# A two-layer LoRA kernel on 8 cores: first transfers in another order, the down rows of A turned inside the second layer

## The chip, the cores and the metric

The kernel runs on the 8 cores of one Trainium2 chip. Every core works on its own 8 of the 64 sequences (256 tokens) and has its own copy of the weights; the cores exchange nothing. The metric is the device time of the slowest core in microseconds, as the median of several executions. The profile shows one execution, on its slowest core unless another core is named.

## What is computed

Cut to what matters, with `ids0` and `ids1` one adapter number for each sequence:

```python
# layer 0: a linear layer with bias and a low-rank adapter of rank 16
x1 = x + (x @ W0.T + bias + (x @ A0[ids0].T) @ B0[ids0].T)
# layer 1: a gated feed-forward block, three adapters of rank 16, SCALE = 0.5
gate = x1 @ Wg.T + SCALE * (x1 @ Ag[ids1].T) @ Bg[ids1].T
up   = x1 @ Wu.T + SCALE * (x1 @ Au[ids1].T) @ Bu[ids1].T
act  = silu(gate) * up                        # F = 1376 columns, padded to 11 blocks of 128
out  = x1 + act @ Wd.T + SCALE * (act @ Ad[ids1].T) @ Bd[ids1].T
```

Everything is float32 with 512 columns in and out.

## The kernel before, in words

**Number format.** Each float32 operand is split into a high part (a cast to fp32r on ScalarE, ACT) and a low part (raw minus high on VectorE, DVE). A product is three matmuls: low times high, high times low, high times high. So every weight block costs a transfer, an ACT cast, a DVE subtraction, and then matmuls on TensorE (PE). The helpers are pairs: `w0_split`/`w0_rest` for layer 0, `wgu_split`/`wgu_rest` for gate and up, `ad_split`/`ad_rest` for the rows of A of the down projection, `bgu_split`/`bgu_rest` for B of gate and up, `agu_split`/`agu_rest`, `x_split`/`x_rest`, `t_split`/`t_rest`.

**Order.** Nothing is scheduled by a planner. Each engine's program is written out by hand and runs strictly in that order; engines meet at semaphores. An instruction that waits holds up all that stands behind it on its engine.

**Transfers.** There are three queues. SP (L192 to L206) issues the rows of adapter numbers, W0 (its first quarter in two halves, `w0_first`, then three quarters `w0`), the mask, and then 33 pieces of 256 KB of the feed-forward weights (`ffn`), in the order g0, u0, g1, u1, d0, g2, u2, d1, g3, u3, d2, ... (g gate, u up, d down, with the block's number). ACT (L243, L244) issues x in three parts and then `const` (identity and bias). POOL (L217) issues six gathers of adapter rows, once DVE has computed the row numbers: a0, a_gu, b0, a_d, b_first (B of blocks 0 to 3), and b_rest (B of blocks 4 to 10 and of the down projection, 1.18 MB). After each gather a tiny memset (`tick`, L221) raises the semaphore `gathered`; SP waits for it ahead of W0's last two quarters (1) and ahead of the pieces 0, 2, 4 and 7 of `ffn` (2, 4, 5, 6). b_rest itself is issued when g1 has landed, so piece 7 (d1) and all that follow wait on SP until then.

**Layer 0 on PE.** W0 times x, quarter by quarter (`w0_tiles`), with the transposes of a0 (L661), the product with the identity that adds x, and the rank product x A0 between them; the transposes of a_gu (L591); two of the four output rows of the last quarter (`w0_rows`); then the transposes of the down rows of A (`ad_transposes`, L596, blocks 0 to 3 and 4 to 7), and the B0 products `b_rows` with the other `w0_rows` between them; last the transposes of blocks 8 to 10. DVE masks the rank product into t (L458), t is split by `t_split(1)`/`t_rest(1)`, b0 by the casts at L316 and the subtraction that follows it.

**Layer 1 on PE.** Block 0 of gate and up ("gu0", written out) needs both splits of g0 and u0 and x1, whose parts ACT (L325) and DVE (L467) make from layer 0's banks. Then gate of block 1, the rank product x1 A_gu, up of block 1, block 2, the three B products `gu_ranks(0)` to `gu_ranks(2)`, and `gu_weights(3, 0)`. From there a steady loop follows: gate, up and ranks of a block, then the down products of the block two before. `gu_weights(3, 0)` waits for `h_raw` of block 0 (L417), because it writes into the bank of PSUM that block 0 used: silu of block 0 on ACT (L285) and the product on DVE have to be done. On ACT silu of block 0 stands behind `wd_split(0)`, `wgu_split(3, 0)` and `wgu_split(3, 1)`. The transposes of the down rows of A land in the three banks of gate and up (`adT_bank`), which are free until block 0, 1 and 2 begin.

Of the kernel before, what the change touches and what calls it, by code (L numbers as in the profile page):

```python
# [24 lines left out]
P = 128  # L25
# [10 lines left out]
J = -(-F // P)  # L36
SCALE = 0.5
X_CUTS = ((0, 1), (1, 2), (2, KT))
# [10 lines left out]
def lora_ffn_program(nc, t, outT):  # L49
    ctx = ExitStack()  # L50
    with ctx:  # L51
        def sb(name, shape, dt=F32):
            return ctx.enter_context(nc.sbuf_tensor(name, shape, dt))
# [28 lines left out]
        zeros = sb("zeros", [P, 1])  # L82
        tick = sb("tick", [P, 6])
        ident = sb("ident", [P, P], F32R)
# [33 lines left out]
        aguT_bank = gu_bank[1:3]  # L118
        adT_bank = gu_bank
        last_rank_bank = gu_bank[J % GURING]  # L120
# [65 lines left out]
        @block.sync  # L186
        def _(sp):

            def load_w0(k):
                sp.dma_start(w0_raw[:, k, :], t["w0"][k - 1]).then_inc(w0_in[k], 16)  # L190

            sp.dma_start(rows_sb[:], t["rows"]).then_inc(rows_in, 16)  # L192
            sp.dma_start(w0_raw[:, 0, HALVES[0]], t["w0_first"][0]).then_inc(w0_first_in[0], 16)
            sp.dma_start(w0_raw[:, 0, HALVES[1]], t["w0_first"][1]).then_inc(w0_first_in[1], 16)
            load_w0(1)
            sp.wait_ge(gathered, 1)
            load_w0(2)
            load_w0(3)
            sp.dma_start(mask_sb, t["mask"]).then_inc(mask_in, 16)

            pieces = [(j, s, arrived[j]) for j in range(J) for s, arrived in enumerate((gate_in, up_in, wd_in))]
            pieces.sort(key=lambda piece: piece[0] + 2 * (piece[1] == 2))
            for n, (j, s, arrived) in enumerate(pieces):
                if n in (0, 2, 4, 7):
                    sp.wait_ge(gathered, {0: 2, 2: 4, 4: 5, 7: 6}[n])
                sp.dma_start(ffn_raw[:, j, s], t["ffn"][j, s]).then_inc(arrived, 16)  # L206
            for tiles in OUT_CUTS:
                for m in range(*tiles):
                    sp.wait_ge((out_even_ready, out_odd_ready)[m % 2], m // 2 + 1)
                sp.dma_start(outT[:, slice(*tiles), :], out_sb[:, slice(*tiles), :]).then_inc(out_done, 16)  # L210
            sp.wait_ge(out_done, 16 * len(OUT_CUTS))

        @block.gpsimd
        def _(pool):
            def gather(dst, arrived, table, rows):

                nc.gpsimd.indirect_dma_start(dst, None, table, bass.IndirectOffsetOnAxis(rows.bitcast(U32), 0)  # L217
                                             ).then_inc(arrived, 16)

            def issued(n):  # L220
                nc.gpsimd.memset(tick[:, n:n + 1], 0.0).then_inc(gathered, 1)  # L221

            ids0, ids1 = rows_sb[:, 0, 0:1], rows_sb[:, 0, 1:2]
            cut = BGU_FIRST * 2 * P
            pool.wait_ge(row_ready, 1)
            gather(a0_raw[:], a0_in, t["a0"], ids0)
            issued(0)
            gather(a_raw[:, 0:2 * H], agu_in, t["a_gu"], ids1)
            issued(1)
            gather(b0_raw[:], b0_in, t["b0"], ids0)  # L230
            issued(2)
            gather(a_raw[:, 2 * H:], ad_in, t["a_d"], ids1)
            issued(3)
            gather(b_raw[:, 0:cut], b_in[0], t["b_first"], ids1)
            issued(4)
            pool.wait_ge(gate_in[1], 16)
            gather(b_raw[:, cut:], b_in[1], t["b_rest"], ids1)
            issued(5)

        @block.scalar  # L240
        def _(act):
            for i, cut in enumerate(X_CUTS):
                act.dma_start(x_raw[:, slice(*cut)], t[f"x{i}"]).then_inc(x_in[i], 16)  # L243
            act.dma_start(const_sb[:], t["const"]).then_inc(const_in, 16)  # L244
            act.wait_ge(zeroed, 1)
            nc.scalar.activation(silu_sb[0][:, 0:1], zeros[:], ACT.Silu)

            def w0_split(k):
# [49 lines left out]
            def x_split(i):  # L298
                own = slice(*X_CUTS[i])
                act.wait_ge(x_in[i], 16)  # L300
                nc.scalar.copy(x_hi[:, own], x_raw[:, own]).then_inc(x_hi_ready, 1)  # L301

            for half, own in enumerate(HALVES):
                act.wait_ge(w0_first_in[half], 16)
                nc.scalar.copy(w0_tile(0)[0][:, own], w0_raw[:, 0, own]).then_inc(w0_hi_ready, 1)  # L305
                x_split(half)
            w0_split(1)
            x_split(2)
            act.wait_ge(const_in, 16)
# [3 lines left out]
            nc.scalar.copy(a0T_hi[:].rearrange("p k c -> p (k c)"), a0T_bank[:]).then_inc(a0T_hi_ready, 1)  # L313
            w0_split(3)
            act.wait_ge(b0_in, 16)
            nc.scalar.copy(bw_hi[:], b0_raw[:]).then_inc(bw_hi_ready, 1)  # L316
            t_split(1)
            agu_split(0)
            agu_split(1)
            wgu_split(0, 0)  # L320
            ad_split(0)
            wgu_split(0, 1)
# [5 lines left out]

            ad_split(1)
            ad_split(2)  # L330
            wgu_split(1, 0)
            wgu_split(1, 1)
            ad_split(3)
            ad_split(4)
            bgu_split(0)
            wgu_split(2, 0)
            act.wait_ge(rankgu_done, 1)
            parts = rank_bank[:].rearrange("p (q part n) -> p q part n", q=NQ, part=2)
            nc.scalar.copy(ranklo_sb[:], parts[:, :, 1]).then_inc(ranklo_ready, 1)
            wgu_split(2, 1)  # L340
            bgu_split(1)
            for s in range(2):
                act.wait_ge(tgu_raw_ready, s + 1)
                nc.scalar.copy(tgu_hi[:, s], tgu_raw[:, s]).then_inc(tgu_hi_ready, 1)
            bgu_split(2)
            wd_split(0)
            wgu_split(3, 0)
# [33 lines left out]
        def _(dve):  # L381
# [60 lines left out]
            for half, own in enumerate(HALVES):  # L442
                dve.wait_ge(w0_hi_ready, half + 1)
                hi, lo = w0_tile(0)
                rest(lo[:, own], w0_raw[:, 0, own], hi[:, own]).then_inc(w0_lo_ready, 1)
                x_rest(half)
            w0_rest(1)
            x_rest(2)
            w0_rest(2)
# [3 lines left out]
            w0_rest(3)  # L453
            dve.wait_ge(bw_hi_ready, 1)
            rest(bw_lo[:], b0_raw[:], bw_hi[:]).then_inc(bw_lo_ready, 1)
            dve.wait_ge(rank0_done, 1)
            dve.wait_ge(mask_in, 16)
            nc.vector.tensor_tensor(t_raw[:], rank_bank[:, 0:TOK], mask_sb, ALU.mult).then_inc(t_raw_ready, 1)  # L458
            t_rest(1)
            agu_rest(0)  # L460
            agu_rest(1)
            wgu_rest(0, 0)
            ad_rest(0)
            wgu_rest(0, 1)
# [6 lines left out]

            ad_rest(1)
            ad_rest(2)
            wgu_rest(1, 0)
            wgu_rest(1, 1)
            ad_rest(3)
            ad_rest(4)
            bgu_rest(0)
            wgu_rest(2, 0)
            dve.wait_ge(ranklo_ready, 1)  # L480
            parts = rank_bank[:].rearrange("p (q part n) -> p q part n", q=NQ, part=2)
            nc.vector.tensor_tensor(ranksum_sb[:], parts[:, :, 0], ranklo_sb[:], ALU.add).then_inc(ranksum_ready, 1)
            dve.wait_ge(ranksum_ready, 1)
            dve.wait_ge(zeroed, 2)
            for s in range(2):
# [6 lines left out]
                last.then_inc(tgu_raw_ready, 1)  # L492
            wgu_rest(2, 1)
            for s in range(2):
                dve.wait_ge(tgu_hi_ready, s + 1)
                rest(tgu_lo[:, s], tgu_raw[:, s], tgu_hi[:, s]).then_inc(tgu_lo_ready, 1)
            bgu_rest(1)
            bgu_rest(2)
            wgu_rest(3, 0)

# [44 lines left out]
        def _(pe):  # L545
# [137 lines left out]
            w0_rows(KT - 1, 1)  # L683
            pe.wait_ge(ad_in, 16)
            ad_transposes(0, 4)
            pe.wait_ge(agu_lo_ready, 1)
            ad_transposes(4, 8)
            pe.wait_ge(bw_lo_ready, 1)
# [6 lines left out]
            b_rows(3, l0_done)  # L695
            pe.wait_ge(agu_lo_ready, 2)
            ad_transposes(8, J)


            pe.wait_ge(ad_lo_ready, 1)  # L700
            pe.wait_ge(wgu_lo_ready, 2)
# [5 lines left out]
            last.then_inc(wgu_used, 2)  # L707
            pe.wait_ge(ad_lo_ready, 3)
            gu_weights(1, 0)

            for k in range(KT):
                for q in range(NQ):
# [4 lines left out]
                              stop=(k == KT - 1 and q == NQ - 1))  # L717
            last.then_inc(rankgu_done, 1)
            gu_weights(1, 1)
            pe.wait_ge(ad_lo_ready, 5)  # L720
            gu_weights(2, 0)
            gu_weights(2, 1)
            pe.wait_ge(tgu_lo_ready, 2)
            for j in range(3):
# [88 lines left out]
```

## Time and profile before

| | us |
|---|---|
| median of 3 runs (91.11 to 91.39) | 91.17 |
| the profiled execution | 90.28 |
| its span on the slowest core (core 1; the others 87.9 to 88.5) | 88.7 |
| PE busy of the span | 77.5 (87%) |
| DVE busy | 51.8 (58%) |
| ACT busy | 44.6 (50%) |
| moved by DMA | 14.54 MB |

The span runs from a core's first to its last instruction; the profiled execution's own time lies 1.6 us above the longest span. The three timed runs lie about 0.9 us above the profiled execution. Times inside the trace are counted from the start of the span.

The page's second part, the span in 40 slices of 2.2 us (each digit is the busy share in tenths), shows three stretches: a start in which DMA is full and PE waits, a middle in which both are full, and from slice 25 on a PE that is full alone:

```profile
PE   0007999959999999799999999999999999999970
DVE  2022555476995395899999919868292421625330
ACT  0633624387890575768977728274470503433140
DMA  0779999999529789999999920000000000000014
```

### The profile page before, as it was taken

The page shows a single profiled execution, that of the slowest core. Times are in us where ns is not written, and L with a number is a line of the kernel's source. Part 1 is how long each engine was busy: PE and PEld are TensorE (multiplying, and loading weights), DVE is VectorE, ACT ScalarE, POOL GpSimd, SP SyncE. Part 2 cuts the span into 40 slices and gives each one's busy share as a digit, 9 for nine tenths or more (in the row PEclk, how much of TensorE's full clock was granted, in tenths as well). Part 3 has the DMA queues.
Part 4 walks back from the last instruction along what each step waited for, and adds up shares of the span by engine and source line. Part 5 has one row for each costly group of instructions (what it writes and reads, how often), then busy time and mean ns, then how long its engine had stood idle before and what let it go on. Part 6 is the DMA issues. An engine that isn't in the chain of part 4 may idle for free.

```text
span 88.7 us, 1974 instructions; the slowest of 8 cores (87.9 to 88.7 us)
## 1 busy us (share of the span) xinstructions
PE 77.5 (87%) x619; PEld 76.3 (86%) x619; DVE 51.8 (58%) x109; ACT 44.6 (50%) x101; POOL 6.7 (8%) x16
## 2 busy tenths in 40 slices
PE   0007999959999999799999999999999999999970
PEld 0006899959999999699999999999999999999960
DVE  2022555476995395899999919868292421625330
ACT  0633624387890575768977728274470503433140
POOL 0098600000400000000000000000000000000000
DMA  0779999999529789999999920000000000000014
GB/s 1 159 203 285 218 336 288 296 303 369 211 74 337 201 269 302 362 305 315 296 349 343 368 107 4 0 0 7 0 4 0 0 0 0 0 7 0 0 68 168
DMA packets 7513, 14.54 MB, mean 164 GB/s; under 512 B 976, under 2 KB 2000, under 8 KB 7376
## 3 DMA queue, kind: packets, MB, share of 16 engines
q1 hardware_dynamic: 6192, 10.36, 36.7%
q0 software_dynamic: 736, 3.47, 12.5%
q10 hardware_dynamic: 576, 0.59, 2.9%
q8 instruction: 5, 0.08, 0.4%
q14 instruction: 4, 0.03, 0.1%
HBM read 13.90 MB, written 0.52 MB: 163 GB/s over the span
## 4 chain that ended last, share of the span: by engine, by line
PE 56%; DMA 28%; POOL 5%; issue 4%; POOLq 1%; DVE 1%; ACT 1%; SPq 0%; DVEq 0%; ACTq 0%
PE gu_bank L547 34%; DMA ffn_raw<-ffn_dram 25%; PE out_bank L547 20%; POOL a_raw L217 3%; DMA rows_sb<-rows_dram 3%; PE rank_bank L547 2%; POOLq L51 1%; POOL b_raw L217 1%; ACT wgu_hi L258 1%; POOL tick L221 1%; DVE x_raw L541 1%; DVE h_raw L417 0%; ACT silu_sb L285 0%; SPq L206 0%; DVE rows_sb L433 0%
## 5 line engine op out<-in xcount | busy, mean ns | idle before, releaser
L547 PE MATMUL gu_bank<-x_parts,wgu_hi 128*128 128x256 f32 x176 | 25.3, 284 | 0.5 <-DVE h_raw L417 0.5
L547 PEld LDWEIGHTS gu_bank<-x_parts,wgu_hi 128*128 128x128 f32 x176 | 23.0, 192 | 0.7 <-issue 0.7
L547 PE MATMUL out_bank<-h_parts,wd_hi 128*128 128x256 f32 x88 | 16.4, 283 | 0.0
L384 DVE TENSOR_TENSOR wgu_lo<-ffn_raw,wgu_hi 128x512 fp32r<-128x512 f32 x22 | 15.1, 689 | 2.0 <-ACT wgu_hi L258 1.3
L547 PE MATMUL gu_bank<-x_parts,wgu_lo 128*128 128x256 f32 x88 | 15.2, 284 | 0.0
L258 ACT CAST wgu_hi<-ffn_raw 128x512 fp32r<-128x512 f32 x22 | 13.6, 622 | 1.2 <-DMA ffn_raw<-ffn_dram 1.1
L547 PEld LDWEIGHTS out_bank<-h_parts,wd_hi 128*128 128x128 f32 x88 | 13.7, 192 | 0.0
L547 PEld LDWEIGHTS gu_bank<-x_parts,wgu_lo 128*128 128x128 f32 x88 | 12.6, 192 | 0.0
L547 PE MATMUL out_bank<-h_parts,wd_lo 128*128 128x256 f32 x44 | 12.5, 283 | 0.0
L417 DVE TENSOR_TENSOR h_raw<-gu_bank,silu_sb 128x256 f32<-128x256 f32 x11 | 4.6, 422 | 11.6 <-ACT silu_sb L285 11.6
L285 ACT ACTIVATE silu_sb<-gu_bank 128x256 f32<-128x256 f32 x11 | 4.2, 381 | 13.7 <-PE gu_bank L547 13.7
L547 PE MATMUL out_bank<-x_hi,wgu_hi 128*128 128x256 f32 x16 | 4.5, 374 | 7.0 <-ACT x_hi L301 6.5
L547 PEld LDWEIGHTS out_bank<-x_hi,wgu_hi 128*128 128x128 f32 x16 | 3.2, 254 | 7.5 <-issue 7.5
L547 PEld LDWEIGHTS out_bank<-h_parts,wd_lo 128*128 128x128 f32 x44 | 8.4, 192 | 0.0
L384 DVE TENSOR_TENSOR wd_lo<-ffn_raw,wd_hi 128x512 fp32r<-128x512 f32 x11 | 7.5, 686 | 0.8 <-ACT wd_hi L270 0.8
L291 ACT CAST h_parts<-h_raw 128x256 fp32r<-128x256 f32 x11 | 4.5, 408 | 5.3 <-DVE h_raw L417 5.3
L270 ACT CAST wd_hi<-ffn_raw 128x512 fp32r<-128x512 f32 x11 | 6.8, 618 | 0.4 <-PE out_bank L547 0.3
L384 DVE TENSOR_TENSOR wgu_lo<-w_raw,wgu_hi 128x512 fp32r<-128x512 f32 (+1 forms) x5 | 2.9, 583 | 6.0 <-ACT wgu_hi L305 4.2
L547 PE MATMUL gu_bank<-tgu_hi,bgu_lo 128*128 128x256 f32 x22 | 6.2, 283 | 0.0
L547 PE MATMUL gu_bank<-tgu_lo,bgu_hi 128*128 128x256 f32 x22 | 6.2, 283 | 0.0
L547 PE MATMUL gu_bank<-tgu_hi,bgu_hi 128*128 128x256 f32 x22 | 6.2, 283 | 0.0
L384 DVE TENSOR_TENSOR h_parts<-h_raw,h_parts 128x256 fp32r<-128x256 f32 x11 | 4.7, 425 | 1.6 <-ACT h_parts L291 1.6
(105 smaller groups left out, 117.4 us busy)
## 6 DMA issues: line engine op xcount, KB each, us to landing
ffn_raw<-ffn_dram SPq DMA_DIRECT2D x33, 256.0 KB, 10.5
w_raw<-w_dram SPq DMA_DIRECT2D x3, 256.0 KB, 7.1
x_raw<-x_dram ACTq DMA_DIRECT2D x2, 128.0 KB, 3.4
w_raw<-w_first_dram SPq DMA_DIRECT2D x2, 128.0 KB, 5.0
x_raw<-x_dram ACTq DMA_DIRECT2D x1, 256.0 KB, 6.2
out_dram<-x_raw SPq DMA_DIRECT2D x1, 256.0 KB, 2.3
out_dram<-x_raw SPq DMA_DIRECT2D x2, 128.0 KB, 1.8
mask_sb<-mask_dram SPq DMA_DIRECT2D x1, 128.0 KB, 8.3
```

What stands on the lines that cost most here:

```text
L51: with ctx:
L217: nc.gpsimd.indirect_dma_start(dst, None, table, bass.IndirectOffsetOnAxis(rows.bitcast(U32), 0)).then_inc(arrived, 16)
L221: nc.gpsimd.memset(tick[:, n:n + 1], 0.0).then_inc(gathered, 1)
L258: nc.scalar.copy(wgu_hi[j % WRING][:, s], ffn_raw[:, j, s]).then_inc(wgu_hi_ready, 1)
L270: nc.scalar.copy(wd_hi[j % RING][:], ffn_raw[:, j, 2]).then_inc(wd_hi_ready, 1)
L285: nc.scalar.activation(silu_sb[j % RING][:], gu_tile(j, 0), ACT.Silu).then_inc(silu_ready, 1)
L291: nc.scalar.copy(h_parts[j % RING][:, 0], h_raw[j % RING][:]).then_inc(h_hi_ready, 1)
L384: return nc.vector.tensor_tensor(lo, raw, f32(hi), ALU.subtract)
L417: nc.vector.tensor_tensor(h_raw[j % RING][:], gu_tile(j, 1), silu_sb[j % RING][:], ALU.mult).then_inc(h_raw_ready, 1)
L541: nc.vector.tensor_scalar(out_sb[:, m, :], out_tile(m), bias_sb[:, m:m + 1], None, ALU.add).then_inc(out_odd_ready, 1)
L547: return nc.tensor.matmul(out, w, v, start=start, stop=stop, skip_group_check=True)
```

## The change

Four things change, and nothing that is computed does.

1. **First transfers.** SP issues x's first part instead of the first half of `w0_first`, and takes over x's third part and `const`; ACT issues the first half of `w0_first`, then loads its function table, and issues x's second part after that. The casts and subtractions of x's second part move behind those of W0's second quarter.
2. **Gathers.** b0 goes ahead of a_gu. SP's first piece of `ffn` waits for the third gather instead of the second. b_rest is issued when g0 has landed instead of g1, and SP waits for it no longer.
3. **t ahead of b0's parts.** On ACT `t_split(1)`, on DVE the mask product and `t_rest(1)`, stand ahead of the split of b0.
4. **The down rows of A.** The 11 transposes leave layer 0: blocks 0 to 3 go behind gu0, blocks 4 to 7 behind the rank product, blocks 8 to 10 behind block 2, directly ahead of `gu_ranks(0)`. They use the bank of block 2 and the rank bank, with new waits for those banks. Their casts and subtractions move with them.

```diff
-        adT_bank = gu_bank
+        adT_bank = [gu_bank[2], gu_bank[2], rank_bank]
...
             sp.dma_start(rows_sb[:], t["rows"]).then_inc(rows_in, 16)
-            sp.dma_start(w0_raw[:, 0, HALVES[0]], t["w0_first"][0]).then_inc(w0_first_in[0], 16)
+            load_x(0)
             sp.dma_start(w0_raw[:, 0, HALVES[1]], t["w0_first"][1]).then_inc(w0_first_in[1], 16)
             load_w0(1)
+            load_x(2)
+            sp.dma_start(const_sb[:], t["const"]).then_inc(const_in, 16)
             sp.wait_ge(gathered, 1)
...
-                if n in (0, 2, 4, 7):
-                    sp.wait_ge(gathered, {0: 2, 2: 4, 4: 5, 7: 6}[n])
+                if n in (0, 2, 4):
+                    sp.wait_ge(gathered, {0: 3, 2: 4, 4: 5}[n])
...
             gather(a0_raw[:], a0_in, t["a0"], ids0)
             issued(0)
+            gather(b0_raw[:], b0_in, t["b0"], ids0)
+            issued(1)
             gather(a_raw[:, 0:2 * H], agu_in, t["a_gu"], ids1)
-            issued(1)
-            gather(b0_raw[:], b0_in, t["b0"], ids0)
             issued(2)
...
-            pool.wait_ge(gate_in[1], 16)
+            pool.wait_ge(gate_in[0], 16)
             gather(b_raw[:, cut:], b_in[1], t["b_rest"], ids1)
-            issued(5)
...
         def _(act):
-            for i, cut in enumerate(X_CUTS):
-                act.dma_start(x_raw[:, slice(*cut)], t[f"x{i}"]).then_inc(x_in[i], 16)
-            act.dma_start(const_sb[:], t["const"]).then_inc(const_in, 16)
+            act.dma_start(w0_raw[:, 0, HALVES[0]], t["w0_first"][0]).then_inc(w0_first_in[0], 16)
             act.wait_ge(zeroed, 1)
             nc.scalar.activation(silu_sb[0][:, 0:1], zeros[:], ACT.Silu)
+            act.dma_start(x_raw[:, slice(*X_CUTS[1])], t["x1"]).then_inc(x_in[1], 16)
...
             w0_split(3)
+            t_split(1)
             act.wait_ge(b0_in, 16)
             nc.scalar.copy(bw_hi[:], b0_raw[:]).then_inc(bw_hi_ready, 1)
-            t_split(1)
             agu_split(0)
             agu_split(1)
             wgu_split(0, 0)
-            ad_split(0)
             wgu_split(0, 1)
...
-            ad_split(1)
-            ad_split(2)
             wgu_split(1, 0)
             wgu_split(1, 1)
-            ad_split(3)
-            ad_split(4)
-            bgu_split(0)
+            ad_split(0)
             wgu_split(2, 0)
+            wgu_split(2, 1)
             act.wait_ge(rankgu_done, 1)
             parts = rank_bank[:].rearrange("p (q part n) -> p q part n", q=NQ, part=2)
             nc.scalar.copy(ranklo_sb[:], parts[:, :, 1]).then_inc(ranklo_ready, 1)
-            wgu_split(2, 1)
-            bgu_split(1)
+            ad_split(1)
+            ad_split(2)
+            bgu_split(0)
...
+            bgu_split(1)
             bgu_split(2)
+            ad_split(3)
+            ad_split(4)
             wd_split(0)
             wgu_split(3, 0)
             wgu_split(3, 1)
...
             w0_rows(KT - 1, 1)
-            pe.wait_ge(ad_in, 16)
-            ad_transposes(0, 4)
-            pe.wait_ge(agu_lo_ready, 1)
-            ad_transposes(4, 8)
             pe.wait_ge(bw_lo_ready, 1)
             pe.wait_ge(t_lo_ready, 1)
             b_rows(0, l0_done)
...
-            pe.wait_ge(agu_lo_ready, 2)
-            ad_transposes(8, J)
-
-
-            pe.wait_ge(ad_lo_ready, 1)
             pe.wait_ge(wgu_lo_ready, 2)
...
-            pe.wait_ge(ad_lo_ready, 3)
+            pe.wait_ge(agu_lo_ready, 2)
+            pe.wait_ge(ad_in, 16)
+            ad_transposes(0, 4)
             gu_weights(1, 0)
...
             last.then_inc(rankgu_done, 1)
+            pe.wait_ge(ad_lo_ready, 1)
+            ad_transposes(4, 8)
             gu_weights(1, 1)
-            pe.wait_ge(ad_lo_ready, 5)
+            pe.wait_ge(ad_lo_ready, 3)
             gu_weights(2, 0)
             gu_weights(2, 1)
+            pe.wait_ge(ranksum_ready, 1)
+            ad_transposes(8, J)
             pe.wait_ge(tgu_lo_ready, 2)
```

DVE's program follows ACT's: `ad_rest(0)` leaves the place ahead of `wgu_rest(0, 1)` and goes behind `wgu_rest(1, 1)`, `ad_rest(1)` and `ad_rest(2)` behind the sum of the rank parts (L482), `ad_rest(3)` and `ad_rest(4)` behind `bgu_rest(2)`.

## Rows read from the trace of the kernel before

**Rows 1.** Spans of the cores, the slowest and the next:

```profile
core 1: 88.7 us, clock 1.000
...
core 7: 88.5 us, clock 1.000
```

**Rows 2.** Chain that ended last, core 1 (start us, us, what):

```profile
24.48 9.63 DMA ffn_raw<-ffn_dram
...
81.95 4.10 PE out_bank L547 x33
```

**Rows 3.** Timeline of PE, core 1, end of layer 0 (start us, us, what):

```profile
19.77 1.07 PE L596 MATMUL gu_bank<-const_sb,a_raw 128*128 128x128 f32 x8 [0.93 <-DMA a_raw<-a_d_dram,rows_sb]
20.60 0.36 PE L547 MATMUL out_bank<-t_hi,bw_lo 128*128 128x256 f32 x1
...
22.82 0.49 PE L596 MATMUL gu_bank<-const_sb,a_raw 128*128 128x128 f32 x3
23.07 0.36 PE L547 MATMUL gu_bank<-x_parts,wgu_lo 128*128 128x256 f32 x1
```

**Rows 4.** Timeline of ACT, core 7, around the cast of u0:

```profile
21.56 0.62 ACT L258 CAST wgu_hi<-ffn_raw 128x512 fp32r<-128x512 f32 x1 [1.00 <-DMA ffn_raw<-ffn_dram]
```

**Rows 5.** Timeline of PE, core 7, the first matmul of gu0:

```profile
23.51 0.36 PE L547 MATMUL gu_bank<-x_parts,wgu_lo 128*128 128x256 f32 x1 [0.50 <-DVE x_parts L467]
```

**Rows 6.** Stretches, core 1: us, busy of PE, PEld, DVE, ACT, POOL, PEclk, DMA share, GB/s:

```profile
12.00:16.00 4.00, 4.00 (x33) 3.96 (x33) 1.98 (x3) 1.65 (x4) 0.00 (x0) 1.00 1.00 308
16.00:20.90 4.90, 3.97 (x35) 3.80 (x34) 3.34 (x6) 2.72 (x6) 0.00 (x0) 1.00 1.00 311
```

**Rows 7.** Timeline of DVE, core 1 (start us, us, what):

```profile
17.13 0.42 DVE L458 TENSOR_TENSOR t_raw<-rank_bank,mask_sb 128x256 f32<-128x256 f32 x1
...
22.39 1.79 DVE L467 SCALAR_TENSOR_TENSOR x_parts<-out_bank,const_sb,x_parts 128x256 fp32r<-128x256 f32 x4
24.20 0.42 DVE L384 TENSOR_TENSOR a0T_hi<-gu_bank,a0T_hi 128x256 fp32r<-128x256 f32 x1
```

**Rows 8.** Timeline of ACT, core 1 (start us, us, what):

```profile
25.01 0.57 ACT L279 CAST x_hi<-gu_bank 128x128 fp32r<-128x128 f32 x2
25.43 0.45 ACT L264 CAST bgu_hi<-b_raw 128x256 fp32r<-128x256 f32 x1
...
29.52 0.37 ACT L339 COPY ranklo_sb<-rank_bank 128x256 f32<-128x256 f32 x1 [3.11 <-PE rank_bank L547]
...
32.51 0.62 ACT L270 CAST wd_hi<-ffn_raw 128x512 fp32r<-128x512 f32 x1
34.24 1.30 ACT L258 CAST wgu_hi<-ffn_raw 128x512 fp32r<-128x512 f32 x2 [1.11 <-DMA ffn_raw<-ffn_dram]
35.44 0.37 ACT L285 ACTIVATE silu_sb<-gu_bank 128x256 f32<-128x256 f32 x1
```

**Rows 9.** Timeline of PE, core 1, blocks 1 to 3 of gate and up:

```profile
29.26 1.17 PE L547 MATMUL gu_bank<-x_parts,wgu_hi 128*128 128x256 f32 x8
...
33.62 0.28 PE L547 MATMUL gu_bank<-tgu_hi,bgu_lo 128*128 128x256 f32 x1
...
36.49 1.18 PE L547 MATMUL gu_bank<-x_parts,wgu_hi 128*128 128x256 f32 x8 [0.55 <-DVE h_raw L417]
```

**Rows 10.** DMA queues, core 1, 26 to 29 us (packets, MB, share of 16 engines):

```profile
q0 software_dynamic: 105, 0.97, 103.1%
```

**Rows 11.** Stretches, core 4, after PE's last matmul (columns as in rows 6):

```profile
85.60:87.50 1.90, 0.00 (x0) 0.00 (x0) 0.20 (x1) 0.00 (x0) 0.00 (x0) 1.00 0.62 217
87.60:88.00 0.40, 0.00 (x0) 0.00 (x0) 0.00 (x0) 0.00 (x0) 0.00 (x0) 0.50 0.00 0
```

**Rows 12.** Timeline of PE, core 2, its first matmuls:

```profile
7.47 0.76 PE L547 MATMUL out_bank<-x_hi,wgu_hi 128*128 128x256 f32 x2 [7.47 <-ACT x_hi L301]
...
11.30 1.05 PE L547 MATMUL out_bank<-x_hi,wgu_lo 128*128 128x256 f32 x4
12.15 0.96 PE L547 MATMUL out_bank<-x_lo,wgu_hi 128*128 128x256 f32 x4
```

More of the change, by code:

```diff
@@ L82, in lora_ffn_program @@
         zeros = sb("zeros", [P, 1])
-        tick = sb("tick", [P, 6])
+        tick = sb("tick", [P, 5])
         ident = sb("ident", [P, P], F32R)
@@ L190, in load_w0, with load_x @@
                 sp.dma_start(w0_raw[:, k, :], t["w0"][k - 1]).then_inc(w0_in[k], 16)
+            def load_x(i):
+                sp.dma_start(x_raw[:, slice(*X_CUTS[i])], t[f"x{i}"]).then_inc(x_in[i], 16)
             sp.dma_start(rows_sb[:], t["rows"]).then_inc(rows_in, 16)
-            sp.dma_start(w0_raw[:, 0, HALVES[0]], t["w0_first"][0]).then_inc(w0_first_in[0], 16)
+            load_x(0)
             sp.dma_start(w0_raw[:, 0, HALVES[1]], t["w0_first"][1]).then_inc(w0_first_in[1], 16)
             load_w0(1)
+            load_x(2)
+            sp.dma_start(const_sb[:], t["const"]).then_inc(const_in, 16)
             sp.wait_ge(gathered, 1)
@@ L305, in _ @@
                 nc.scalar.copy(w0_tile(0)[0][:, own], w0_raw[:, 0, own]).then_inc(w0_hi_ready, 1)
-                x_split(half)
+                if half == 0:
+                    x_split(0)
             w0_split(1)
+            x_split(1)
             x_split(2)
@@ L445, in _ @@
                 rest(lo[:, own], w0_raw[:, 0, own], hi[:, own]).then_inc(w0_lo_ready, 1)
-                x_rest(half)
+                if half == 0:
+                    x_rest(0)
             w0_rest(1)
+            x_rest(1)
             x_rest(2)
@@ L453, in _ @@
             w0_rest(3)
-            dve.wait_ge(bw_hi_ready, 1)
-            rest(bw_lo[:], b0_raw[:], bw_hi[:]).then_inc(bw_lo_ready, 1)
             dve.wait_ge(rank0_done, 1)
@@ L459, in _ @@
             t_rest(1)
+            dve.wait_ge(bw_hi_ready, 1)
+            rest(bw_lo[:], b0_raw[:], bw_hi[:]).then_inc(bw_lo_ready, 1)
             agu_rest(0)
@@ L462, in _ @@
             wgu_rest(0, 0)
-            ad_rest(0)
             wgu_rest(0, 1)
@@ L469, in _ @@
                                                ALU.subtract).then_inc(x1_lo_ready, 1)
-            ad_rest(1)
-            ad_rest(2)
             wgu_rest(1, 0)
             wgu_rest(1, 1)
-            ad_rest(3)
-            ad_rest(4)
-            bgu_rest(0)
+            ad_rest(0)
             wgu_rest(2, 0)
+            wgu_rest(2, 1)
             dve.wait_ge(ranklo_ready, 1)
@@ L482, in _ @@
             nc.vector.tensor_tensor(ranksum_sb[:], parts[:, :, 0], ranklo_sb[:], ALU.add).then_inc(ranksum_ready, 1)
+            ad_rest(1)
+            ad_rest(2)
             dve.wait_ge(ranksum_ready, 1)
@@ L492, in _ @@
                 last.then_inc(tgu_raw_ready, 1)
-            wgu_rest(2, 1)
+            bgu_rest(0)
             for s in range(2):
@@ L498, in _ @@
             bgu_rest(2)
+            ad_rest(3)
+            ad_rest(4)
             wgu_rest(3, 0)
```

## The prediction, made before the changed kernel was run

> **What bounds the kernel now.** I read the cores first: core 1 sets the span with 88.7 us, core 7 follows with 88.5 [rows 1]. Then the chain that ended last: it runs through transfers into the thirties, the last of them a piece of the feed-forward weights that SP issued at 24.48, and ends in 4.10 us of unbroken matmuls [rows 2]. PE is the bound of the second half; what comes before decides when that half begins. So I looked for PE's last waits. On core 1 there are two behind the start: 0.93 us for the down rows of A ahead of the eight transposes at 19.77 [rows 3], and 0.55 us ahead of block 3 at 36.49 [rows 9], the end of the chain through SP's wait for b_rest. Core 7 has neither of the two, yet is only 0.2 us shorter; its last wait is 0.50 us ahead of gu0, for x1's parts [rows 5].
>
> The row that matters most is therefore ACT's cast of u0 on core 7: ACT sits idle 1.00 us until that piece has landed, casts at 21.56 [rows 4], and gu0 starts at 23.51 [rows 5], 1.95 us later: cast, subtraction, and x1's first parts behind both, because ACT and DVE take u0 ahead of x1. Core 1 is hardly different: x1's first low part begins at 22.39 and is a quarter of 1.79 us long [rows 7], so gu0 could start at about 22.9 and does at 23.07 [rows 3]. **Layer 1 begins when u0 has landed, plus about 2 us**, and PE is just ready then. u0 lands when it does because the transfer engines are full: their share is 1.00 from 12 us to 20.9 us, at 308 and 311 GB/s [rows 6].
>
> **The change, part by part.**
>
> *First transfers and gathers.* The same bytes are asked for, in another order and from other queues. Ahead of u0 stand x, W0, const, mask, a0, a_gu, b0, a_d and g0 as before, and b_first beside it. With engines that are full [rows 6], order among these moves their landings but not u0's. SP's wait for the third gather instead of the second delays the issue of g0 by about one gather, which costs nothing while earlier pieces still fill SP's queue. PE may well start earlier and do layer 0 earlier, with t ahead of b0's parts; the product with the mask, now at 17.13 [rows 7], moves forward too. But gu0 cannot follow: term 0 to -0.3 us on core 1, 0 on core 7, whose gu0 already waits for that chain. I take 0; the bounds are +0.5 (x2 and const now stand in SP's own queue ahead of u0) and -1.5 (u0 would have to gain the time of b_first's bytes).
>
> *The wait for the down rows.* The 0.93 us disappear [rows 3], and what is late next is u0: worth nothing beyond the term above.
>
> *The transposes.* Eight take 0.83 us (19.77 to 20.60) and three 0.25 (22.82 to 23.07) [rows 3], 1.08 us together. They stood where PE would have waited for u0. Behind gu0 PE has no idle time except core 1's 0.55 us, so they lie wholly on the path: +1.08.
>
> *A new wait ahead of block 2.* Blocks 4 to 7 are turned into block 2's bank, which must be read out before `gu_weights(2, 0)`. Count from the end of the rank product on PE (29.26 before [rows 9]). PE turns four (0.42) and does 12 matmuls at 0.12 (18 take 2.22 us in [rows 3]), so it asks for the bank at 1.86. ACT copies the low rank part from 0.26 (29.52 [rows 8]), finds the transposes done at about 0.7 (the row of eight lasts 0.24 us past the start of the next [rows 3]), and casts twice, 0.3 apart and 0.4 long like the 256-column cast at 25.43 [rows 8], until 1.4; DVE waits for both casts and subtracts twice at 0.42 [rows 7], overlapping, until 2.3. Stall 0.4; bounds 0 (ACT gets to them sooner) and 1.0 (u2's cast, which now stands ahead of them, is late).
>
> *A new wait ahead of block 3.* Blocks 8 to 10 are turned directly ahead of `gu_ranks(0)`, and ACT's program has their two casts ahead of `wd_split(0)`, `wgu_split(3, 0)`, `wgu_split(3, 1)` and silu of block 0. From the start of `gu_ranks(0)` PE works 18 x 0.12 = 2.16 us. ACT may begin at 0.34, needs 0.42 for the two casts (25.01 to 25.43), 0.5 for the down weights (0.62 long at 32.51, overlapping), and 1.2 from the first cast of block 3 to silu (34.24 to 35.44) [rows 8], 0.15 of which was a landing: silu at 2.3 to 2.5. From silu to PE's block 3 it was 36.49 - 35.44 = 1.05 [rows 8, 9]. PE is let on at 3.4, 1.2 us late; bounds 0.8 and 1.4. Before, ACT did these two casts during block 1; the cover is gone.
>
> *SP's wait for b_rest.* Piece 7 and all later ones are issued some ten us earlier, so the landing behind core 1's 0.55 us goes: -0.55 on core 1, nothing on core 7. What is late next there is the wait just counted.
>
> *Casts and subtractions of the down rows, t ahead of b0's parts, one tick less:* ACT and DVE do as much as before, and outside the two waits PE does not wait for them: 0.
>
> **Sum.** Core 7: 0 + 1.08 + 0.4 + 1.2 = +2.7, from 88.5 to 91.2. Core 1: -0.3 + 1.08 + 0.4 + 1.2 - 0.55 = +1.8, to 90.5. The slowest core goes from 88.7 to 91.2, +2.5: the profiled execution from 90.28 to 92.8, and, as the median lies 0.9 above it, the median from 91.17 to **93.7 us**. By the bounds of the two waits it is 93.0 to 94.5, by those of u0 down to 92.2.
>
> **Rivals.**
>
> *PE's clock falls in the wait for u0* (chance 0.27, 95.9 us). Layer 0 loses its transposes and the wait, so it ends at 22.82 - 0.83 - 0.93 = 21.1 [rows 3] at the latest, and with t earlier perhaps at 19.6, while gu0 starts at 22.9 to 23.5. PE then stands idle for 1.8 to 3.9 us, after being busy. On core 4 the granted clock was still 1.00 up to 87.5 and 0.50 from 87.6, with no matmul since 85.6 at the latest [rows 11]: 2.0 us of idleness have been enough there. The price: core 2's first four-matmul groups take 0.85 us (11.30 to 12.15 [rows 12]), 0.21 a matmul against 0.12, from 7.47 to about 13. Five us at that pace lose about 2.2: 93.7 + 2.2 = 95.9. For it: eight cores, and the slowest counts. Against it: the idle time may be at the short end. The Trainium skill (TensorE: Matmul & The Clock Gate, Part 1: The HAM clock gate) says the same against this change, that an idle PE drops to 1.2 GHz and gets 2.4 GHz back only by sustained work. On the drop core 4's row agrees with it.
>
> *b_rest starves u1 and u2* (0.08, 94.7 us). b_rest now starts as soon as g0 has landed, while u1 and u2 are still queued. In its three us in the trace its queue took all engines, 103.1% with no packet of another queue [rows 10], though SP had issued pieces by then. u1 would land near 27, u2 near 29, just as ACT needs u2 ahead of the rank copy; one us later costs one us. The Trainium skill (DMA: Bandwidth & Descriptors, Queues, rings and completion order) has each engine take turns between queues packet by packet, by which SP's pieces would go on between b_rest's and the sum would stand. In rows 10 they did not.
>
> *Faster* (0.08, 90.7 us). The mechanism is u0 alone: if the new order of the first transfers brings it 3 us earlier, gu0 starts when PE's layer 0 ends, at 20.3 instead of 23.5: -3.2 + 2.7 = -0.5. It decides from 2.7 us on. For it, engines that are only partly used in the first five microseconds could be filled better; against it the share of 1.00 for nine microseconds ahead of u0 [rows 6].
>
> *No change* (0.05, 91.2). u0 comes 1.5 us earlier and ACT gets to the casts sooner than I count, so that both waits nearly vanish.
>
> **How the numbers follow.** My forecast has 0.52, the clock 0.27, starving 0.08: slower 0.87. Faster 0.08, same 0.05, where 0.3% (0.27 us) is about what a measurement of this kernel can tell from no change. The predicted time is the likeliest case's, 93.7. The range takes in its bounds, the starved case and most of the clock's: 91.4 to 96.2; below lie the faster and the unchanged case (0.13), above a clock that falls on an unlucky core. The likeliest case's own range is 92.2 to 94.5.
>
> **What would show it.** PE's first matmul earlier than before; the last matmul of layer 0 near 20 and then an idle stretch of PE that ends with x1's parts or u0's subtraction; ACT's cast of u0 still near 21; transposes behind gu0; a wait of about 0.4 us ahead of block 2, for the down rows' subtraction, and of about 1.2 us ahead of block 3, for `h_raw`; no SP wait for b_rest. Matmuls 0.21 us apart after gu0 would be the clock. I am wrong if ACT casts u0 before 19, or if PE passes block 3 without a wait.

## The result and the profile after

The changed kernel takes **94.88 us** (median of 4 runs, 94.04 to 94.95) against 91.28 us before (4 runs, 91.11 to 91.66): ratio 1.037, interval 1.030 to 1.044. The profiled execution took 94.82 us. The ratios leave out runs over 1.5% above the fastest of the same kernel, and for the changed kernel a fall of TensorE's clock, the subject of much of what follows, can put a run there; so where that fall is the question, I give the runs one by one.

The cores after, to be held against [rows 1]:

```profile
core 0: 91.5 us, clock 1.000
core 1: 92.1 us, clock 0.981
core 2: 91.3 us, clock 1.000
core 3: 93.3 us, clock 0.977
core 4: 91.3 us, clock 0.999
core 5: 92.1 us, clock 0.981
core 6: 90.8 us, clock 1.000
core 7: 91.8 us, clock 0.981
```

There are two kinds of core: four at 1.00 (90.8 to 91.5 us) and four near 0.98 (91.8 to 93.3). Even the first kind are longer than the longest core before, 88.7. Where PE waits on core 3, the slowest (us in total, times, longest):

```profile
PE out_bank L554 <- issue: 6.0, 2, 5.0
PE gu_bank L554 <- DVE x_parts L473: 2.1, 1, 2.1
PE gu_bank L554 <- DVE h_raw L422: 1.0, 1, 1.0
PE gu_bank L554 <- DVE a0T_lo L389: 0.4, 1, 0.4
```

The first row is the start. The other three are, by size, the idle time ahead of gu0, the wait ahead of block 3 and the one ahead of block 2. The wait for the down rows [rows 3] is gone. PE's timeline on core 3 (start, length, line, operation, tiles, shape, count, idle time before and who ended it):

```profile
20.81 0.28 PE L554 MATMUL out_bank<-t_hi,bw_hi 128*128 128x256 f32 x1
23.21 0.36 PE L554 MATMUL gu_bank<-x_parts,wgu_lo 128*128 128x256 f32 x1 [2.12 <-DVE x_parts L473]
...
31.34 0.62 PE L603 MATMUL gu_bank<-const_sb,a_raw 128*128 128x128 f32 x4
31.71 1.20 PE L554 MATMUL gu_bank<-x_parts,wgu_hi 128*128 128x256 f32 x8
32.75 0.64 PE L554 MATMUL gu_bank<-x_parts,wgu_lo 128*128 128x256 f32 x4
33.81 1.19 PE L554 MATMUL gu_bank<-x_parts,wgu_hi 128*128 128x256 f32 x8 [0.42 <-DVE a0T_lo L389]
...
36.76 0.49 PE L603 MATMUL rank_bank<-const_sb,a_raw 128*128 128x128 f32 x3
37.00 0.36 PE L554 MATMUL gu_bank<-tgu_hi,bgu_lo 128*128 128x256 f32 x1
...
40.40 1.19 PE L554 MATMUL gu_bank<-x_parts,wgu_hi 128*128 128x256 f32 x8 [1.00 <-DVE h_raw L422]
```

Layer 0 ends at 20.8, two microseconds sooner than in [rows 3], and gu0 still starts at 23.2: PE stands idle for what it used to fill with transposes. ACT on the same core says why, and holds both later waits (its row at 21.26 is the cast of u0):

```profile
21.26 0.62 ACT L261 CAST wgu_hi<-ffn_raw 128x512 fp32r<-128x512 f32 x1 [1.79 <-DMA ffn_raw<-ffn_dram]
21.78 1.56 ACT L329 ACTIVATE x_parts<-out_bank,const_sb 128x256 fp32r<-128x256 f32 x4
...
31.59 0.37 ACT L340 COPY ranklo_sb<-rank_bank 128x256 f32<-128x256 f32 x1 [1.30 <-PE rank_bank L554]
32.05 0.38 ACT L282 CAST a0T_hi<-gu_bank 128x256 fp32r<-128x256 f32 x1
32.31 0.38 ACT L282 CAST a0T_lo<-gu_bank 128x256 fp32r<-128x256 f32 x1
...
37.34 0.54 ACT L282 CAST x_hi<-rank_bank 128x128 fp32r<-128x128 f32 x2 [1.57 <-PE rank_bank L603]
37.76 0.64 ACT L273 CAST wd_hi<-ffn_raw 128x512 fp32r<-128x512 f32 x1
38.28 1.15 ACT L261 CAST wgu_hi<-ffn_raw 128x512 fp32r<-128x512 f32 x2
39.33 0.40 ACT L288 ACTIVATE silu_sb<-gu_bank 128x256 f32<-128x256 f32 x1
```

u0 is still cast near 21, as in [rows 4]; the mean over the eight cores went from 20.90 to 20.73. gu0 starts 1.95 or 1.96 us behind that cast on every one of the eight cores, as it did on core 7 before [rows 4, 5]. Ahead of block 3, silu of block 0 stands behind five casts, two of them for the transposes that PE has just made; it starts 2.33 us after `gu_ranks(0)` (39.33 - 37.00).

What sets the two kinds of core apart is the clock. Stretches on core 3 (us; busy time and count of PE, PEld, DVE, ACT, POOL; granted clock, DMA share, GB/s), and then core 0's third one:

```profile
21.10:23.20 2.10, 0.00 (x0) 0.02 (x1) 1.22 (x3) 1.94 (x5) 0.00 (x0) 1.00 1.01 297
23.20:24.00 0.80, 0.79 (x6) 0.80 (x7) 0.80 (x3) 0.80 (x3) 0.00 (x0) 1.00 1.01 350
24.10:27.40 3.30, 3.30 (x18) 3.30 (x17) 1.34 (x3) 0.28 (x1) 0.00 (x0) 0.50 1.00 341
27.50:29.50 2.00, 2.00 (x19) 2.00 (x18) 0.15 (x1) 0.84 (x2) 0.00 (x0) 1.00 0.94 244
```

```profile
24.10:27.40 3.30, 3.30 (x30) 3.30 (x29) 0.90 (x3) 0.58 (x1) 0.00 (x0) 1.00 0.99 308
```

PE has been idle for 2.1 us; it resumes at 1.00 (2.4 GHz) and falls to 0.50 (1.2 GHz) 0.9 us later, for 3.3 us. In that stretch it issues 18 matmuls where core 0 issues 30: 12 x 0.12 = 1.4 us lost; in the fall core 3's matmuls start 0.21 us apart, where they otherwise start 0.12 apart. PE's share is 1.00 on both: a busy share doesn't show the fall, the count does.

The cores without the fall show the other possible disturbance. Core 2's ACT, and core 0's DMA queues from 25 to 27 us (packets, MB, share of 16 engines):

```profile
28.64 1.22 ACT L261 CAST wgu_hi<-ffn_raw 128x512 fp32r<-128x512 f32 x2 [2.13 <-DMA ffn_raw<-ffn_dram]
```

```profile
q0 software_dynamic: 54, 0.50, 80.0%
q1 hardware_dynamic: 54, 0.10, 16.1%
```

On core 2 ACT waits 2.1 us for g2, and u2 lands just behind it, while b_rest's gather (q0) has 73% of the engines there and 80% on core 0. u2's cast stands ahead of the two casts that free block 2's bank, so PE's wait there is 1.67 us on core 2 and 0.93 on core 0; on the other six cores, the four fallen ones among them, it is 0.42.

From the start of gu0 to the last matmul PE took 62.2 us before on five cores, and 62.4 to 63.0 on the other three. After, cores 4 and 6 take 65.2, cores 0 and 2 take 65.7 and 66.5, the four fallen ones 66.7.

### The profile page after: what moved, and what is told of

Same layout as the page of the kernel before. It is cut to its first block, busy times and chain, and to the rows that moved or that the text cites. A ratio compares the mean times of both kernels' runs of the same rounds, so it can differ in the third digit from the quotient of the medians.

```text
span 93.3 us, 1971 instructions; the slowest of 8 cores (90.8 to 93.3 us)
## 1 busy us (share of the span) xinstructions
PE 80.3 (86%) x619; PEld 79.0 (85%) x619; DVE 51.9 (56%) x109; ACT 44.5 (48%) x101; POOL 6.8 (7%) x15
## 4 chain that ended last, share of the span: by engine, by line
PE 66%; DMA 16%; issue 5%; ACT 3%; DVE 3%; SPq 2%; POOL 1%; DVEq 0%; ACTq 0%; POOLq 0%
PE gu_bank L554 42%; PE out_bank L554 19%; DMA ffn_raw<-ffn_dram 14%; PE rank_bank L554 4%; DMA rows_sb<-rows_dram 2%; ACT wgu_hi L261 2%; POOL a_raw L222 1%; PE gu_bank L603 1%; SPq L190 1%; DVE x_parts L473 1%; DVE x_raw L548 1%; DVE h_raw L422 0%; SPq L204 0%; DVE a0T_lo L389 0%; ACT a0T_lo L282 0%
## 5 line engine op out<-in xcount | busy, mean ns | idle before, releaser
L554 PE MATMUL gu_bank<-x_parts,wgu_hi 128*128 128x256 f32 x176 | 27.1, 292 | 1.4 <-DVE h_raw L422 1.0
L554 PEld LDWEIGHTS gu_bank<-x_parts,wgu_hi 128*128 128x128 f32 x176 | 24.3, 200 | 1.8 <-issue 1.8
L554 PE MATMUL gu_bank<-x_parts,wgu_lo 128*128 128x256 f32 x88 | 15.9, 292 | 2.1 <-DVE x_parts L473 2.1
L554 PEld LDWEIGHTS gu_bank<-x_parts,wgu_lo 128*128 128x128 f32 x88 | 13.3, 200 | 2.3 <-issue 2.3
```

Source lines behind the costliest of these rows:

```text
L554: return nc.tensor.matmul(out, w, v, start=start, stop=stop, skip_group_check=True)
```

## The experiments

**Which part costs the time?** `e1_ad_home` is the changed kernel with the down rows of A turned in layer 0, as before; `e2_ad_only` is the kernel before with only their move. `e5_sp_only` is the kernel before with b_rest gathered behind g0 and without SP's wait for it, `e6_first_only` the kernel before with the new first transfers, order of gathers and t ahead of b0's parts.

```diff
 # e1, against the changed kernel (ACT and DVE likewise)
-        adT_bank = [gu_bank[2], gu_bank[2], rank_bank]
+        adT_bank = gu_bank
...
             w0_rows(KT - 1, 1)
+            pe.wait_ge(ad_in, 16)
+            ad_transposes(0, 4)
+            pe.wait_ge(agu_lo_ready, 1)
+            ad_transposes(4, 8)
```

```diff
 # e5, against the kernel before
-                if n in (0, 2, 4, 7):
+                if n in (0, 2, 4):
...
-            pool.wait_ge(gate_in[1], 16)
+            pool.wait_ge(gate_in[0], 16)
```

> The changed first transfers, gathers, order of t and b0, and SP without its wait for b_rest, but the down rows of A turned in layer 0 as before. Theory (the loss is the transposes' way: 1.1 us of PE behind gu0, the waits ahead of block 2 and block 3, and the clock that falls while PE waits for u0): gu0 about 2 us behind u0's landing, as before, granted clock 1.000 on every core, no wait for h_raw, 90.7 to 91.5 us. Rival (the new order of transfers makes u0, u1 or u2 late, and that costs): 92.5 us or more, with PE waiting for weights.

> The kernel before with the down rows' transposes, casts and subtractions moved as in the change, nothing else. Theory: 1.1 us of transposes, 0.4 us of wait ahead of block 2 and 1.0 ahead of block 3 behind gu0, so 93.3 to 94.0 us if the clock stays; layer 0 ends later than with the whole change, so PE's idle stretch ahead of gu0 is under 2 us and the clock falls on fewer cores or none. Rival (the transfers cost): 91.0 to 91.8 us.

> The kernel before with one thing changed: b_rest is gathered when g0 has landed and SP does not wait for it. Theory A (what the change gains beside the down rows comes from here, from cores on which block 3 waited for h_raw behind late weights): 0.4 to 0.8 us faster than before, no wait for h_raw on any core. Theory B (it comes from the first transfers): no change, within 0.3 us of before.

> The kernel before with the new first transfers, order of gathers and t ahead of b0's parts; b_rest and SP's wait for it as before. Theory A: u0 is cast at the same time as before, 20.8 us on the mean of the cores, and so is gu0; no change, within 0.3 us. Theory B: 0.4 to 0.8 us faster.

Measured, ratio to the kernel before on the same chip: e1 0.992 (0.988 to 0.996), e2 **1.028** (1.019 to 1.037), e5 0.999 (0.996 to 1.002), e6 1.004 (1.000 to 1.008). The loss is the move of the down rows; the other parts change nothing by themselves. In e6's profiled execution (94.60 us, not in the ratio) block 3 waits 4.3 and 3.1 us for `h_raw` on cores 2 and 3, because pieces of `ffn` land late, and the clock falls on both. The profiles of e1, e5 and e11, which lack SP's wait for b_rest, show no wait for `h_raw`; whether SP's wait made those pieces late isn't shown. e2's waits are those of the changed kernel, 0.41 or 0.42 and 1.00 us on all eight cores, and in three of its four runs one or two cores are at 0.98.

Does the rest gain 0.8%, as e1 has it? `e11_ad_home_again` is the same kernel, beside `e9_after_again`, the changed kernel unaltered:

> The kernel with the down rows of A turned in layer 0 and the rest of the change, once more on this chip. If the gain of 0.8% seen before is the kernel's: 0.988 to 0.996 of before. If it was that chip's runs of before: 0.998 to 1.004, as the two halves of it gave.

> The changed kernel once more, beside the three others of this call. 1.030 to 1.043 of before; the granted clock falls on two to four cores while PE waits for u0.

e11 gave 0.998 (0.994 to 1.002): the gain did not come again, and with e5 and e6 I take the rest as worth nothing that can be told. e9 gave 1.032 (1.023 to 1.041) without its three longest runs; the median of all six is 94.06. Its runs were 92.63 with no core near 0.98, 93.05 and 93.66 with one, 94.47 with two, 95.11 with three, 94.63 with six; the four runs of the result had three or four. So the clock falls on some core in 9 of the changed kernel's 10 runs, and the one run without is the quickest. In 62 runs of the kernel before beside these experiments, 8 had such a core; e11 had one in 4 of 13 runs, and in its profiled execution the fall follows a wait too, 2.14 us on core 1 for the down rows in layer 0.

**Is the idle time ahead of gu0 what lowers the clock?** `e3_keep_busy` fills it with 16 transposes of the identity into a bank that gu0 then writes over.

```diff
             b_rows(3, l0_done)
+            for i in range(16):
+                nc.tensor.transpose(gu_bank[0][:, cols(i % 4)], ident_raw, ident_raw)
             pe.wait_ge(wgu_lo_ready, 2)
```

> The changed kernel with 16 more transposes of the identity into block 0's bank, 1.7 us of PE work whose result is not used, in the stretch in which PE waits for u0. Theory: the clock stays at 1.000 on every core and gu0 starts no later; the slowest core loses its 1.5 us at 1.2 GHz: 93.0 to 93.6 us. Rival (the clock falls on cores, but what follows would wait for ACT and DVE anyway): 94.5 to 95.0 us with the clock at 1.000.

PE on core 2, and that core's wait ahead of block 2:

```profile
20.76 1.91 PE L700 MATMUL gu_bank<-const_sb 128*128 128x128 f32 x16
22.49 0.36 PE L554 MATMUL gu_bank<-x_parts,wgu_lo 128*128 128x256 f32 x1
```

```profile
PE gu_bank L554 <- DVE a0T_lo L389: 1.2, 1, 1.2
```

The fall went from three of its five runs (93.19, 93.34, 93.48; 94.70 has one fallen core, and in 99.79 four cores are at 0.83 to 0.93). The median, 93.48, is in the range that I expected, but the ratio, 1.035 (1.026 to 1.044), can't be told from the changed kernel's 1.037: cores whose clock holds get to block 2 sooner, and some wait there for u2 behind b_rest, 1.2 us on cores 2 and 4. One cost had hidden the other. `e10_busy_b_rest` takes both away: the same 16 transposes, and b_rest gathered once u2 has landed.

```diff
 # e10, against e3
-            pool.wait_ge(gate_in[0], 16)
+            pool.wait_ge(up_in[2], 16)
             gather(b_raw[:, cut:], b_in[1], t["b_rest"], ids1)
```

> The changed kernel with the 16 idle transposes and with b_rest gathered when u2 has landed instead of g0. Theory (cores that keep their clock reach block 2 sooner and wait there for u2, which stands behind b_rest; that took back part of what the clock was worth): the wait ahead of block 2 is 0.4 us on all cores and 1.2 on none, and the time is 1.6 to 2.2 us under the changed kernel, 1.012 to 1.022 of before. Rival (b_rest does not matter): some cores still wait over 0.8 us ahead of block 2, the time is within 1.2 us of the changed kernel.

Waits on core 4, and core 2's queues from 24 to 31 us:

```profile
PE gu_bank L554 <- DVE h_raw L422: 1.0, 1, 1.0
PE gu_bank L554 <- DVE a0T_lo L389: 0.4, 1, 0.4
```

```profile
q1 hardware_dynamic: 1184, 2.16, 94.7%
q0 software_dynamic: 15, 0.14, 5.4%
```

93.09 us, 1.029 (1.024 to 1.035), six runs within 92.75 to 93.63, no fallen core in any; the wait ahead of block 2 is 0.42 on all eight; on six of them 0.3 to 1.2 us of idle time are left ahead of gu0, and the clock holds. The waits are those of my expectation, the time is not: 0.97 us under e9 (94.06), where I had 1.6 to 2.2 and the rival had up to 1.2. I had taken the clock and the wait for u2 off one after the other, and a core pays one of them, not both. What b_rest costs the slowest core in time isn't shown: e3's 1.035 and e10's 1.029 have intervals that overlap. What is left, 2.5 us over the kernel before, is the cost without clock and without starving.

**Is the wait ahead of block 3 the order of ACT's program?** `e4_silu_first` casts and subtracts the last down rows behind silu of block 0 instead of ahead of it. `e7_busy_silu` joins that with e3.

```diff
             bgu_split(2)
-            ad_split(3)
-            ad_split(4)
             wd_split(0)
...
                 silu(j)
+                if j == 0:
+                    ad_split(3)
+                    ad_split(4)
```

> The changed kernel with the last two casts and subtractions of the down rows (blocks 8 to 10) behind silu and the product of block 0 instead of ahead of them. Theory: the 1.0 us wait ahead of block 3 is that order alone, so it goes and the time falls by 1.0 to 1.2, to 93.6 to 93.9 us; the clock still falls on some cores. Rival (silu of block 0 would be late through the other casts anyway): less than 0.4 us.

> The changed kernel with both cures: 16 idle transposes while PE waits for u0, and the last casts of the down rows behind silu of block 0. Theory: the clock's loss and the wait ahead of block 3 add up, so both go: 2.4 to 2.9 us less than the changed kernel, a ratio to before of 1.005 to 1.015; what is left are 1.1 us of transposes and 0.4 or more ahead of block 2, less the 0.7 that the other parts gain. Rival (they overlap): ratio 1.02 or more.

e4: 1.024 (1.015 to 1.032). PE's waits on its slowest core, core 0:

```profile
PE gu_bank L555 <- DVE x_parts L474: 2.6, 1, 2.6
...
PE gu_bank L555 <- DVE a0T_lo L390: 0.4, 1, 0.4
```

No wait for `h_raw` is left, and from `gu_ranks(0)` to the first down matmul PE takes 5.84 us instead of 7.06 (36.88 to 42.72 on this core; 37.00 to 44.06 on core 3 of the changed kernel): 1.2 us, as expected (the time, 93.03, is below the 93.6 to 93.9 that I had put). The clock goes on falling, on two to five cores in each run. e7: 1.018 (1.013 to 1.023), four runs within 91.37 to 92.15, no fallen core. Less good than the 1.005 to 1.015 expected, though the interval rules out neither 1.015 nor the rival's 1.02: its transposes (1.1) and a wait of 0.42 to 0.85 ahead of block 2 remain.

**What would the idea need?** If u0 sets gu0, the down rows belong between layer 0 and gu0, and u0 has to land sooner. `e8_u0_sooner` turns all eleven there, into three banks free by then, and gathers b_first only behind g0 and b_rest behind u2, with SP waiting for neither. `e12_ad_between` has the transposes there, and the gathers as in the changed kernel.

```diff
 # e8, against the changed kernel; e12 has only the parts on adT_bank and PE (ACT and DVE likewise)
+        adT_bank = [gu_bank[1], gu_bank[2], rank_bank]
...
-            gather(b_raw[:, 0:cut], b_in[0], t["b_first"], ids1)
-            issued(4)
             pool.wait_ge(gate_in[0], 16)
+            gather(b_raw[:, 0:cut], b_in[0], t["b_first"], ids1)
+            pool.wait_ge(up_in[2], 16)
             gather(b_raw[:, cut:], b_in[1], t["b_rest"], ids1)
...
             b_rows(3, l0_done)
+            pe.wait_ge(ad_in, 16)
+            pe.wait_ge(agu_lo_ready, 1)
+            ad_transposes(0, 4)
+            pe.wait_ge(agu_lo_ready, 2)
+            ad_transposes(4, 8)
+            ad_transposes(8, J)
             pe.wait_ge(wgu_lo_ready, 2)
```

> The changed transfers, but b_first is gathered only when g0 has landed and b_rest when u2 has, without SP waiting for either; the down rows of A are turned between layer 0 and gu0, while PE waits for u0, into the banks of blocks 1 and 2 and the rank bank. Theory (gu0 starts about 2 us after u0 has landed, and PE is the bound from there): without b_first's 0.5 MB beside it u0 is cast near 19.4, gu0 starts near 21.4 and the time is 1.0 to 1.8 us under before, the granted clock 1.000. Rival (u0 is not the bound, or a_d, B or the late weights take its place): within 0.5 us of the kernel with the down rows turned in layer 0.

> As the kernel with u0 sooner, but b_first and b_rest gathered as in the changed kernel: the down rows are turned between layer 0 and gu0 and nothing else differs from the kernel that turns them in layer 0. Theory (u0's landing sets gu0): u0 is cast near 20.8, gu0 starts near 22.8 and the time is that of the kernel that turns them in layer 0, within 0.4 us; u0 sooner gains its 1.0 us over this one. Rival (what gained there was the place of the transposes): 0.7 us or more under the kernel that turns them in layer 0.

PE on e8's slowest core, core 2, and its cast of u0:

```profile
20.50 1.03 PE L603 MATMUL gu_bank<-const_sb,a_raw 128*128 128x128 f32 x8
21.37 0.49 PE L603 MATMUL rank_bank<-const_sb,a_raw 128*128 128x128 f32 x3
21.61 0.36 PE L554 MATMUL gu_bank<-x_parts,wgu_lo 128*128 128x256 f32 x1
```

```profile
19.57 0.62 ACT L261 CAST wgu_hi<-ffn_raw 128x512 fp32r<-128x512 f32 x1 [0.53 <-issue]
```

e8 takes **89.14 us, ratio 0.989 (0.985 to 0.993)**, less than both kernels. Layer 0, transposes and gu0 follow each other without a wait on this core. u0 is cast at 19.73 (mean of the cores) instead of 20.73, gu0 starts at 21.9 instead of 22.7 (23.0 in the kernel before); on five of the eight cores PE, not u0, is now what gu0 waits for (2.0 to 2.7 us behind u0's cast). e12 gives 0.993 (0.989 to 0.997): 89.81 us beside e11's 90.14 on the same chip, and by the ratios some 0.4 us over e8, less than the 1 us I had put on u0 alone, and with intervals that overlap: its u0 is cast at 20.11, not near 20.8 as I had it, and only 0.38 later than e8's.

## Why the prediction was right, and where its sizes were off

93.7 us and a loss were predicted; it is 94.88, inside the range. The likeliest case and its largest rival are both in the result: the sum is right, and the clock was put down as the exception where it is the rule. 94.88 lies above the likeliest case's own range, which ended at 94.5; the whole range holds it because it took in most of the rival. (The lower bounds of the two waits give 92.9, not 93.0.)

- **gu0 is set by u0: right.** Term 0, bounds +0.5 and -1.5. Mean over the cores, u0's cast moved by -0.17 and gu0 by -0.3, while layer 0 ended 2 us sooner. The new order of transfers, SP's wait and t ahead of b0's parts buy nothing (e5, e6, e11). One sign that I had named didn't come: PE's first matmul is not earlier (5.98 against 6.04, mean of the cores).
- **Transposes, +1.08: right.** 31.34 to 31.71 for four and 36.76 to 37.00 for three on core 3; [rows 3] gave the durations.
- **Ahead of block 2, +0.4: right in kind, a little small.** On core 3 ACT's copy begins 0.25 after the rank product's end (31.34) and the casts at 0.71, where I had 0.26 and 0.7. The idle time is 0.42. But PE is let on 2.47 after that end, not at 2.3, and its last matmul would have been followed 0.12 after its start: counted from start to start the wait is 0.6.
- **Ahead of block 3, +1.2: right.** From `gu_ranks(0)`: casts at 0.34 (as predicted), silu at 2.33 (2.3 to 2.5), PE let on at 3.40 (3.4). Idle 1.00, from start to start 1.16. e4 shows that the place of the two casts and their subtractions is the cause.
- **The sum, +2.7 on a core: +3.0** on cores 4 and 6, whose clock held and whose u2 was in time (65.2 - 62.2). e10, without fall and without starving, is 93.09 - 90.58 = 2.5 us over the kernel before, which is the +2.5 of the forecast, in part by luck: gu0 is 0.3 to 0.4 sooner and the sum on a core 0.3 larger than I had them, and the two cancel. In the only run of the changed kernel without a fallen core the difference is 92.63 - 90.58 = 2.05.
- **The clock falls in the wait for u0: chance 0.27, price 2.2. This is the mis-sized step.** It happened in 9 of 10 runs, and costs 1.5 us on a core: from gu0 to the rank product core 3 takes 6.33 us (23.21 to 29.54), core 0 takes 4.81. I had found the idle time (1.8 to 3.9 us; it is 1.5 to 2.5) and the rate (0.21 us a matmul) and then held "the idle time may be at the short end" against it; and for the price I took the length of a stretch at the start [rows 12], five us, where this one lasts 3.3. For that start the profile's clock column shows no fall (1.00 from 7 to 13 us), so those rows gave a pace and not the clock; the pace, 0.21, is that of core 3 at 0.50. In the 10 runs the fall took 27 of 80 cores: 0.27 would have been near for one core, and with eight cores some core falls nearly always and is then the slowest. The Trainium skill (TensorE: Matmul & The Clock Gate, Part 1: The HAM clock gate) has an idle PE drop to 1.2 GHz; core 3's rows agree on the drop, behind 2.1 us of idleness.
- **b_rest starves u2: chance 0.08.** It happened on two of eight cores (0.93 and 1.67 us ahead of block 2), and on no fallen one: a core that has lost 1.5 us to the clock reaches block 2 when u2 has landed. So the two costs don't add up, and e3, which cured one, laid the other bare. My reading of [rows 10], that a gather keeps other queues out, was wrong in kind: SP's pieces do go on beside b_rest, 54 packets to 54 on core 0, but a packet of the gather carries 0.50 MB / 54 = 9.3 KB and one of SP's 0.10 MB / 54 = 1.9 KB, so the gather has 80% of the engines. The Trainium skill (DMA: Bandwidth & Descriptors, Queues, rings and completion order) has the queues take turns packet by packet, and this count agrees with it, as do those of the seven other cores (52 to 62 packets of the gather, 53 to 66 of SP's from 25 to 27 us). Why no packet of SP's shows in [rows 10] stays open; there SP's pieces were issued behind the gather (24.11 and 22.99 us), here ahead of it.
- **Faster, through u0:** not here, but the mechanism is sound. e8, where u0 is cast 1.0 us sooner, gains 1.25 us (90.39 to 89.14).

Left open: why the clock falls on one core and holds on another after the same idleness. Core 7 in e9 held after 2.58 us, core 5 in e2 fell after 1.84. What the 16 transposes of e3 show is that filling the gap takes the fall away (one fallen core in 14 runs of e3, e7 and e10, without the 99.79), not why one core falls and another doesn't.

## What to carry to other kernels

Work that fills a wait costs nothing where it stands; before moving it, find the transfer that ends the wait, and if that doesn't move, every microsecond taken out ahead of it comes back behind it. An instruction moved on one engine drags casts and copies on the others, and these queue in program order: look for what stands behind them (here silu of block 0), and empty first the bank that PE needs first (e4). On eight cores a disturbance that hits one core sometimes is a cost of nearly every run, so give it the chance of the slowest core, not of one.

## What of the hardware was unexpected

- The fall of the clock can come late: the idle time of core 3 ended at 23.21, and PE ran at 1.00 until 24.0 and at 0.50 from 24.1 to 27.4. There the slow matmuls stand behind work that looks healthy, and the idle time before it. It is so on three of the four fallen cores (on core 7 the clock is 1.00 from 22.3 to 23.5 and 0.50 from 23.7); on core 1 it is 0.50 from 22.6, and PE resumes at 22.67.
- The gather's larger packets gave it the engines: at equal counts (54 and 54), 9.3 KB against 1.9 KB, 80% to 16%.
- A profile can hide one wait behind another cost: the 1.2 us for u2 in e3 are on no core of the changed kernel whose clock fell.
